# A gated cross-attention and sparse feed-forward block on eight cores: the first pair of heads worked off head by head, with ScalarE normalising the later heads' tokens

## The chip, the cores and the metric

One Trainium2 chip, eight cores. Two cores share one batch of four; each takes every second query (256 of 512) and all 1601 keys. The cores don't exchange anything. The time is that of the slowest core, in microseconds of device time.

## The reference, cut to what matters

```python
# x (4, 512, 512), ctx (4, 1601, 512), 16 heads of 32
x = x + tanh(g_xattn) * mha(layernorm(x), ctx, ctx)   # no projections; key j hidden from query i if j > i + (1601 - 512)
x = x + tanh(g_ffn) * ffn(layernorm(x))
def ffn(x):                                           # inner size 2048
    h = silu(x @ w_gate) * (x @ w_up)
    h = keep the 2 largest |h| of each 4 neighbours
    return h @ w_down
```

## The kernel before, in words

Everything is float32 in value. Scores are made with three products of rounded parts (high, low): keys and queries of a head are stacked on 96 partitions as (hi, hi, lo) against (hi, lo, hi), in `k_stack` and `q_stack`. A 97th row holds ones in the keys and minus the row maximum in the queries, so the score matmul gives the score less the maximum.

The attention goes over eight pairs of heads (u = 0 to 7). For a pair TensorE first makes the score chunks of both heads with queries on partitions (`score_max`, L878, 14 chunks of up to 512 keys, NCH = 7 a head, a ring of three PSUM banks). VectorE reads each chunk's maximum (`read_max`, L673), joins them (`join_max`, L684), TensorE turns the result into a row (`max_row`, L897) and ScalarE copies it into `q_stack` (`copy_row`, L556). Then come 13 key tiles of 128 (the last has 65), two to a step, seven steps: TensorE makes the scores with keys on partitions, both heads side by side in one bank (`score`, L907), adds a mask to tiles 8 to 12 (`hide`, L924), ScalarE takes the exponential (L601), and one step later TensorE multiplies the values, to which a column of ones is joined (`values`, L932; output 33 rows for each head in `ps_o`). The output is copied (`copy_o`, L563), turned (`turn_o`, L947), divided and added to x (`add_attention`, L695) during the next pair. The chunks of the pair after are spread over the steps (CHUNKS_OF, L100 to L110); from u = 2 on the first three chunks of pair u + 2 are done in the last step of pair u (EARLY_CHUNKS). For pair 4, `wait_keys` (L866) makes TensorE wait at the first such chunk for the stacked keys of a later group.

Where the keys come from. Pairs 0 to 3 come already stacked three times (k3): ScalarE rounds a part into `k_stack` (`round_first`, L550), POOL subtracts to get the low part (`split_first`, L332), both in the order of FIRST_PARTS (L323): 9 parts for pairs 0 and 1, 8 for pair 2 (parts 10 to 17), 8 for pair 3. The rounding of parts 10 to 25 stands behind single exponentials: ROUND_AT and ROUND_FIRST (L344), tiles 1 to 8 of pairs 0 and 1. Pairs 4 to 7 come as two groups kT: ScalarE rounds them (`round_k`, L524, at tiles 10 and 12 of pair 1 for the first), POOL makes the low part, and SP fills `k_stack` with twelve DMAs from SBUF to SBUF (`fill_stack`, L378), six of which (two heads) make up what the fifth pair needs.

The order of SP's queue is written by hand (L403 to L428): x and k3 of pairs 0 and 1, values, k3 of pairs 2 and 3 (`load_first`), the fills of the later heads' queries (`fill_queries`), then kT (`load_k`, L367), then four weight loads of 1 MB (`load_w`), then the fills. Each waits in order. `load_k` waits until POOL has subtracted the last part of pair 2:

```python
sp.wait_ge(k3_lo_ready, parts_until(2, 1, SK))                     # L369
QUARTERS = [(0, 512), (512, 1024), (1024, 1024 + MASK_W), (1024 + MASK_W, SKP)]   # L322
```

Before all this, VectorE makes mean and root of each token (`ln_rstd`, L476), normalises the first four heads three times over (`norm_queries`, L508) and, behind the 14 chunks, the other 384 columns (`norm_tokens`, L503, called at L737). TensorE turns those in the first pair's first step (`turn_groups`, L856), ScalarE rounds them (`round_groups`), VectorE makes the low part, and SP's `fill_queries` spreads them. Between the first chunks TensorE does warm matmuls on zeros (`keep_warm`, L959). The feed-forward part follows the attention.

Of the kernel before, what the change touches and what calls it, by code (L numbers as in the profile page):

```python
# [43 lines left out]
def build(nc, SK, x, k3, kT, v, consts, g_xattn, g_ffn, w_gate, w_up, w_down, out):  # L44
# [54 lines left out]
    EARLY_CHUNKS = sum(CHUNKS_AT[JOIN_STEP:])  # L99
    CHUNKS_OF = {}  # L100
    for u in range(PAIRS):
# [25 lines left out]
    with ExitStack() as es, ExitStack() as attention, ExitStack() as ffn:  # L127
# [25 lines left out]
        tmp_s = keep("tmp_s", [P, QT])  # L153
        warm = keep("warm", [P, 512], BF16)
# [20 lines left out]
        oT = att_sb("oT", [64 + VW, SQ])  # L175
        ident_b = att_sb("ident_b", [P, P], BF16)
# [66 lines left out]
        ln_chain = sem("ln_chain")  # L243
        xn_ready = sem("xn_ready")
# [46 lines left out]
        def wait_slot(eng, q):  # L291

            if q >= W_SLOTS:
                kind, j = ORDER[q - W_SLOTS]
                eng.wait_ge(*((gate_ready, 2 * j + 2), (up_ready, 2 * j + 2), (kept_used, j + 1))[kind])
            elif q == EARLY_SLOTS:
                eng.wait_ge(s_ready, KT * PAIRS)
# [9 lines left out]

        def score_bank(u, kt):
# [3 lines left out]
            return ps_s[(KT * u + (kt % 4 if u == PAIRS - 1 else kt)) % 2]  # L312
# [19 lines left out]
        def split_first(eng, i):  # L332
# [17 lines left out]
        SPLIT_Q = {0: range(len(QG_BANKS))}  # L350

        EARLY_PERIOD = PAIRS - EARLY_SLOTS
# [5 lines left out]
        def _(sp):  # L358
# [13 lines left out]
            def load_v(g):  # L372
                if g >= 2:

                    sp.wait_ge(pv_done, KT * (2 * g - 2))
                sp.dma_start(v_ones[:, g % 2, :, :, :], v[g]).then_inc(v_loaded[g % 2], 16)

            def fill_stack(g):  # L378
# [3 lines left out]
                for j in range(HG):  # L382

                    sp.wait_ge(s_ready, KT * (2 * (g - 2) + j // 2 + 1))
# [46 lines left out]
        def _(pool):  # L431
# [28 lines left out]
            pool.tensor_copy(ident_b[:, :], ident)  # L460
            pool.tensor_copy(band_b[:, :, :], band_sb.unsqueeze(1).to_broadcast([P, 2, BAND])).then_inc(masks_ready, 1)
# [54 lines left out]
        def _(act):  # L516
# [39 lines left out]
            def copy_row(u):  # L556

                act.wait_ge(row_ready, u + 1)
# [3 lines left out]

            def copy_o(u):  # L563

                act.wait_ge(pv_done, KT * (u + 1))
                if u >= 1:

                    act.wait_ge(o_turned, u)
                act.activation(oT[:, :], ps_o[u % 2][0:64 + VW, 0:SQ], ACT.Copy).then_inc(o_copied, 1)
# [15 lines left out]
            for i in range(ORDER_Q[0], ORDER_Q[1]):  # L585
                round_first(i)
            round_q(2)
# [4 lines left out]
            copy_row(0)  # L592

            for u in range(PAIRS):
                for kt in range(KT):
                    e, K, q0 = KT * u + kt, key_rows(kt), q_start(kt)
# [560 lines left out]
```

## Time and profile before

| | us |
|---|---|
| median of 3 runs (lowest, highest) | 218.83 (218.81, 222.56) |
| the profiled execution | 218.26 |
| its span, core 3, the slowest | 216.2 |
| spans of cores 0 to 7 | 212.7, 214.8, 212.9, 216.2, 215.7, 212.6, 216.0, 215.7 |
| mean granted clock of cores 0 to 7 | 0.991, 0.984, 0.991, 0.976, 0.976, 0.984, 0.976, 0.976 |

A time in a view is counted from the start of the core's span. PE is TensorE, PEld its weight loads, DVE VectorE, ACT ScalarE, POOL GpSimd, SP SyncE with the DMA queue that it issues. In a timeline the bracket gives the idle time before an instruction and what ended it. Matmuls overlap in the records, so the distance of starts is what a group costs.

### The profile page before, as it was taken

The numbers are of one execution on the slowest core, as the hardware profiler recorded it, in microseconds if no ns is written. First come the engines' busy times: TensorE is split into PE (matmuls) and PEld (weight loads), VectorE is DVE, ScalarE is ACT, GpSimd is POOL, SyncE is SP. The second block draws the span as 40 slices with busy tenths as digits, with TensorE's granted clock in tenths as the row PEclk, the third lists the DMA queues.
The fourth block names the chain that finished last, engine by engine and source line by source line (L and its number), as shares of the span: only waits on it lengthen the run. The fifth ranks groups of instructions, "written<-read, shape, count | busy, mean of one in ns | idle before, by whom it ended". The sixth has DMA issues, their size and how long they took to land.

```text
span 216.2 us, 3755 instructions; the slowest of 8 cores (212.6 to 216.2 us)
## 1 busy us (share of the span) xinstructions
PE 199.0 (92%) x1389; PEld 143.5 (66%) x1389; DVE 134.8 (62%) x342; ACT 127.7 (59%) x252; POOL 70.4 (33%) x58
## 2 busy tenths in 40 slices
PE   5369789999999999999999999999998969999995
PEld 2044355665666656666666655499997959998884
DVE  2758996378675776757666221927397395586723
ACT  2067378686844856658766695129983986953100
POOL 9189959095600050622606344000110110110000
PEclk9967999999999999999999999999999996999999
DMA  5879969599999629940000000996889999398002
GB/s 144 214 211 341 241 175 203 140 280 286 365 271 234 206 46 206 214 164 0 0 3 0 0 3 0 270 303 244 326 164 276 267 221 215 70 199 177 2 0 97
DMA packets 8042, 36.63 MB, mean 169 GB/s; under 512 B 1484, under 2 KB 2892, under 8 KB 5720
## 3 DMA queue, kind: packets, MB, share of 16 engines
q1 hardware_dynamic: 6584, 29.58, 47.3%
q0 software_dynamic: 864, 6.29, 15.0%
q10 hardware_dynamic: 576, 0.53, 1.0%
q8 instruction: 11, 0.18, 0.3%
q14 instruction: 7, 0.06, 0.1%
HBM read 29.74 MB, written 0.52 MB: 140 GB/s over the span
## 4 chain that ended last, share of the span: by engine, by line
PE 69%; DVE 15%; ACT 9%; DMA 4%; issue 1%; SPq 0%
PE ps_o L941 20%; PE ps_max L894 13%; PE ps_s L919 11%; PE ps_o L1064 9%; PE ps_max L1047 5%; DMA k_raw<-k 4%; PE ps_s L1047 4%; ACT w_late_hi L576 3%; DVE xn L505 2%; DVE max_part L682 1%; PE ps_o L962 1%; ACT k_stack L553 1%; DVE kept L804 1%; PE ps_m L903 1%; ACT w_early_hi L576 1%
## 5 line engine op out<-in xcount | busy, mean ns | idle before, releaser
L601 ACT ACTIVATE probs<-ps_s 128x512 f32<-128x512 f32 (+4 forms) x98 | 48.2, 530 | 28.1 <-PE ps_s L929 13.8
L682 DVE TENSOR_REDUCE max_part<-ps_max 128x1 f32<-128x512 f32 (+1 forms) x80 | 49.3, 646 | 20.6 <-PE ps_max L894 20.0
L941 PE MATMUL ps_o<-probs,v_ones 128*33 128x256 f32 (+4 forms) x416 | 48.9, 353 | 0.0
L894 PE MATMUL ps_max<-k_stack,q_stack 96*128 96x512 f32 (+2 forms) x112 | 45.6, 440 | 1.2 <-DVE q_stack L663 0.9
L338 POOL TENSOR_TENSOR k_stack<-k_raw,k_stack 32x512 fp32r<-32x512 f32 (+4 forms) x25 | 31.5, 1284 | 13.8 <-ACT k_stack L553 13.6
L919 PE MATMUL ps_s<-q_stack,k_stack 97*128 97x256 f32 (+1 forms) x196 | 33.0, 286 | 0.1
L941 PEld LDWEIGHTS ps_o<-probs,v_ones 128*33 128x33 f32 (+1 forms) x416 | 19.5, 110 | 19.1 <-issue 4.4
L438 POOL TENSOR_TENSOR w_early_lo<-w_early_raw,w_early_hi 128x512 fp32r<-128x512 f32 x16 | 20.4, 1277 | 33.7 <-ACT w_early_hi L576 33.7
L894 PEld LDWEIGHTS ps_max<-k_stack,q_stack 96*128 96x128 f32 x112 | 20.9, 198 | 15.0 <-issue 4.9
L919 PEld LDWEIGHTS ps_s<-q_stack,k_stack 97*128 97x128 f32 (+1 forms) x196 | 27.7, 185 | 3.5 <-ACT probs L601 1.5
L553 ACT ACTIVATE k_stack<-k_raw 96x512 fp32r<-96x512 f32 (+4 forms) x25 | 15.3, 626 | 8.5 <-DMA k_raw<-k 8.5
L576 ACT ACTIVATE w_early_hi<-w_early_raw 128x512 fp32r<-128x512 f32 x32 | 20.2, 631 | 0.0
L679 DVE CUSTOM_DVE_ANT_0 hidden_out<-ps_max,consts_sb 128x322 f32<-128x322 f32 (+1 forms) x32 | 14.5, 454 | 8.0 <-PE ps_max L894 7.8
L962 PE MATMUL ps_o<-warm 128*128 128x512 bf16 x33 | 13.1, 487 | 2.3 <-DVE ps_o L655 2.3
L445 POOL TENSOR_TENSOR kT_lo<-kT_raw,kT_hi 128x1024 fp32r<-128x1024 f32 (+1 forms) x4 | 7.0, 1763 | 19.8 <-ACT kT_hi L533 19.8
L1047 PE MATMUL ps_max<-xT_hi,w_late_hi 128*128 128x256 f32 x32 | 9.7, 304 | 3.0 <-DVE silu L816 3.0
L474 POOL DMA_DIRECT2D w_early_lo<-w_down x4 | 3.5, 863 | 27.0 <-ACT w_early_lo L579 27.0
L1064 PE MATMUL ps_o<-w_early_lo,kept_hi 128*128 128x512 f32 (+1 forms) x32 | 12.0, 376 | 0.0
L1064 PE MATMUL ps_o<-w_early_hi,kept_hi 128*128 128x512 f32 (+1 forms) x32 | 12.0, 376 | 0.0
L1064 PE MATMUL ps_o<-w_early_hi,kept_lo 128*128 128x512 f32 (+1 forms) x32 | 12.0, 376 | 0.0
L816 DVE SCALAR_TENSOR_TENSOR silu<-silu,ps_max 128x512 f32<-128x512 f32 x8 | 5.5, 686 | 8.5 <-ACT silu L634 8.5
L647 ACT ACTIVATE mag<-hid 128x512 f32<-128x512 f32 x8 | 5.0, 627 | 8.9 <-DVE hid L826 8.9
(129 smaller groups left out, 371.3 us busy)
## 6 DMA issues: line engine op xcount, KB each, us to landing
k_raw<-k SPq DMA_DIRECT2D x8, 600.8 KB, 9.2
w_early_raw<-w_down SPq DMA_DIRECT2D x4, 1024.0 KB, 7.9
w_early_lo<-w_down POOLq DMA_DIRECT2D x4, 1024.0 KB, 9.7
v_ones<-v SPq DMA_DIRECT2D x4, 858.0 KB, 12.0
k_stack<-kT_hi SPq DMA_DIRECT2D x16, 200.2 KB, 4.4
w_early_raw<-w_gate SPq DMA_DIRECT2D x2, 1024.0 KB, 15.1
w_early_raw<-w_up SPq DMA_DIRECT2D x2, 1024.0 KB, 17.8
w_late_raw<-w_gate SPq DMA_DIRECT2D x2, 1024.0 KB, 10.1
```

What stands on the lines that cost most here:

```text
L338: eng.tensor_tensor(lo, k3_raw[2 * HD:3 * HD, r % 2, hh, a:b], lo.bitcast(F32), ALU.subtract).then_inc(k3_lo_ready, 1)
L438: pool.tensor_tensor(lo[:, s], w_raw(q)[:, s], hi[:, s].bitcast(F32), ALU.subtract).then_inc(w_lo_pool, 1)
L553: act.activation(k_stack[0:3 * HD, 2 * r + hh, a:b], k3_raw[:, r % 2, hh, a:b], ACT.Copy).then_inc(k3_hi_ready, 1)
L576: act.activation(hi[:, s], w_raw(q)[:, s], ACT.Copy).then_inc(w_hi_ready, 1)
L601: act.activation(probs[0:K, e % P_RING, :, q0:SQ], score_bank(u, kt)[0:K, :].rearrange("p (h q) -> p h q", h=2)[:, :, q0:SQ], ACT.Exp, sca ...
L682: dve.tensor_reduce(part, bank[:, 0:w], AX.X, ALU.max).then_inc(max_read, 1)
L894: pe.matmul(bank[:, 0:w], q_stack[0:3 * HD, 2 * u + hh, P * t:P * t + P], k_stack[0:3 * HD, slot(2 * u + hh), a:a + w], start=True, stop=T ...
L919: last = pe.matmul(bank[0:K, SQ * hh:SQ * hh + SQ], k_stack[:, slot(h), P * kt:P * kt + K], q_stack[:, h, :], start=hh == 0, stop=hh == 1 ...
L941: last = pe.matmul(ps_o[u % 2][64 * hh:64 * hh + VW, q0:SQ], v_ones[0:K, g % 2, kt, 2 * (u % 2) + hh, 0:VW], probs[0:K, e % P_RING, hh, q0 ...
L962: pe.matmul(bank[:, :], warm[:, 0:P], warm[:, :], start=True, stop=True)
L1047: last = pe.matmul(bank[n % 2][:, SQ * mm:SQ * mm + SQ], w[:, c, 2 * d + mm, :], xx[:, c, :], start=mm == 0 and c == 0 and k == 0, stop=mm ...
L1064: last = pe.matmul(bank[:, 0:b - a], x[:, j, m, P * t:P * t + P], w[:, m, a:b], start=j == first and m == 0 and k == 0, stop=j == JB - 1 a ...
```

## The change

The first pair is worked off as two units, one for each head. A score bank then holds two key tiles of one head instead of one key tile of two heads. Each head's output is gathered in its own bank `ps_o[hh]`, even tiles in rows 0 to 32 and odd tiles in rows 64 to 96; `turn_o(0)` adds the two with a matrix `merge` that POOL makes at the start. Ahead of the first scores stand ten chunks (all seven of head 0 and three of head 1), in the order FIRST_ORDER; the other four and the 14 of pair 1 are spread over the 14 steps. `copy_row_alone`, `copy_o_alone`, `join_alone`, `max_row_alone`, `score_alone`, `values_alone` and `exp_tiles` do for one head what the functions without `alone` do for two. Semaphore counts change with `exp_of`. The turns of the two query groups are in steps 0 and 1 of head 0. ScalarE normalises the 384 later columns (`norm_rest`), two activations that subtract the mean and two that scale, between the roundings of parts 6 and the third query rounding; VectorE makes the negated mean for it. ScalarE rounds six parts of pair 2 in head 1's steps and the last two of pair 2 and all of pair 3 behind tiles 0 to 9 of pair 1.

```diff
+    ALONE = 2
+    UNITS = ALONE + PAIRS - 1
+    FIRST_ORDER = [0, PER_T[0], 1, 2] + list(range(PER_T[0] + 1, NCH)) + list(range(NCH, 2 * NCH))
+    AHEAD = NCH + M_BANKS
+    ALONE_AT = [[1, 1, 1, 1, 2, 2, 1], [2, 2, 2, 2, 1, 0, 0]]
+    ALONE_ROW = (4, JOIN_STEP)
...
-        ROUND_AT = (1, 2, 3, 4, 5, 6, 7, 8)
-        ROUND_FIRST = {((i - AT_START) // len(ROUND_AT), ROUND_AT[(i - AT_START) % len(ROUND_AT)]): i
-                       for i in range(AT_START, len(FIRST_PARTS))}
+        ROUND_AT = (0, 1, 2, 3, 4, 5, 6, 7, 8, 9)
+        ROUND_FIRST = {(1, kt): i for kt, i in zip(ROUND_AT, range(AT_START + 6, len(FIRST_PARTS)))}
...
-        SPLIT_Q = {0: range(len(QG_BANKS))}
+        SPLIT_Q = range(len(QG_BANKS))
+        ROUND_ALONE = {(1, 0): (0,), (1, 1): (1,), (1, 2): (2,), (1, 3): (3,), (1, 5): (4,), (1, 6): (5,)}
...
+            pool.tensor_tensor(merge[:, :], ident[:, 0:VW], ident[:, 64:64 + VW], ALU.add)
...
+            def norm_rest():
+                act.wait_ge(mean_turned, 1)
+                for t in range(QT):
+                    act.activation(xn[:, t, P:D], x_sb[:, t, P:D], ACT.Identity, bias=neg_mean[:, t:t + 1]
+                                   ).then_inc(xn_centred, 1)
+                for t in range(QT):
+                    act.wait_ge(xn_centred, t + 1)
+                    act.activation(xn[:, t, P:D], xn[:, t, P:D], ACT.Copy, scale=root[:, t:t + 1]).then_inc(xn_ready, 1)
...
+            norm_rest()
             round_q(2)
             for i in range(ORDER_Q[1], AT_START):
                 round_first(i)
             act.wait_ge(gates_loaded, 32)
             act.activation(tanhs[:, :], gates[:, :], ACT.Tanh).then_inc(tanh_ready, 1)
-            copy_row(0)
-
-            for u in range(PAIRS):
+            copy_row_alone(0)
+
+            for hh in range(ALONE):
+                for step in range(len(STEPS)):
+                    exp_tiles(hh, step)
+                    if hh == 0 and step in SPLIT_Q:
+                        round_groups(step)
+                    if hh == 1 and step == 1:
+                        copy_o_alone(0)
+                    for i in ROUND_ALONE.get((hh, step), ()):
+                        round_first(AT_START + i)
...
+            for u in range(1, PAIRS):
...
+            dve.tensor_scalar(neg_mean[:, :], mv[:, :, 0], -1.0, None, ALU.mult).then_inc(mean_turned, 1)
             for i in range(2):
                 rest_q(i)
             dve.wait_ge(consts_loaded, 16)
-            for i in range(2 * NCH):
+            for i in FIRST_ORDER[:NCH]:
                 read_max(0, i)
-            join_max(0)
+            join_alone(0)
             rest_q(2)
-            norm_tokens(dve, P, D)
+            for i in FIRST_ORDER[NCH:AHEAD]:
+                read_max(0, i)
...
+            def score_alone(hh, step):
+                e, tiles = exp_alone(hh, step), STEPS[step]
+                if e >= 2:
+                    pe.wait_ge(exp_done, e - 1)
...
+                for i, kt in enumerate(tiles):
+                    K = key_rows(kt)
+                    last = pe.matmul(ps_s[e % 2][0:K, SQ * i:SQ * i + SQ], k_stack[:, slot(hh), P * kt:P * kt + K],
+                                     q_stack[:, hh, :], start=i == 0, stop=kt == tiles[-1] and not hiding,
+                                     skip_group_check=True)
...
+            for hh in range(ALONE):
+                for step in range(len(STEPS)):
+                    if step == 0:
+                        pe.wait_ge(row_copied, hh + 1)
+                    score_alone(hh, step)
+                    if hh == 0 and step in SPLIT_Q:
+                        turn_groups(step)
+                    chunks = CHUNKS_ALONE[hh, step]
+                    for pair, i in chunks[:-1]:
+                        score_max(pair, i)
+                    if step >= 1:
+                        values_alone(hh, step - 1)
+                    elif hh >= 1:
+                        values_alone(hh - 1, len(STEPS) - 1)
+                    for pair, i in chunks[-1:]:
+                        score_max(pair, i)
+                    if step == ALONE_ROW[hh]:
+                        if hh + 1 < ALONE:
+                            max_row_alone(hh + 1)
+                        else:
+                            max_row(1)
```

## Rows read from the trace of the kernel before

**Rows 1.** The page of core 3, part 1.

```profile
PE 199.0 (92%) x1389; PEld 143.5 (66%) x1389; DVE 134.8 (62%) x342; ACT 127.7 (59%) x252; POOL 70.4 (33%) x58
```

**Rows 2.** Timeline of PE, core 3: start, length, instruction, idle before.

```profile
20.40 0.50 PE L894 MATMUL ps_max<-k_stack,q_stack 96*128 96x322 f32 x1
...
25.29 0.70 PE L919 MATMUL ps_s<-q_stack,k_stack 97*128 97x256 f32 x4
...
27.89 0.66 PE L863 MATMUL ps_o<-consts_sb,xn 128*128 128x128 f32 x4 [1.44 <-DVE xn L505]
...
40.88 0.74 PE L919 MATMUL ps_s<-q_stack,k_stack 97*128 97x256 f32 x4
```

**Rows 3.** Timeline of DVE, core 3.

```profile
24.74 3.10 DVE L505 TENSOR_SCALAR xn<-x_sb,mv,root 128x384 f32<-128x384 f32 x2
```

**Rows 4.** Timeline of ACT, core 3.

```profile
17.32 0.57 ACT L539 ACTIVATE q_stack<-ps_o 96x512 fp32r<-96x512 f32 x1
17.80 0.67 ACT L553 ACTIVATE k_stack<-k_raw 96x578 fp32r<-96x578 f32 x1
19.08 1.63 ACT L553 ACTIVATE k_stack<-k_raw 96x1024 fp32r<-96x1024 f32 x2 [0.61 <-DMA k_raw<-k]
...
41.43 1.08 ACT L601 ACTIVATE probs<-ps_s 128x512 f32<-128x512 f32 x2 [0.58 <-PE ps_s L919]
```

**Rows 5.** Chain that ended last, core 3, from 43.0: start, length on the chain.

```profile
43.73 0.99 PE ps_o L941 x8
44.72 0.34 PE ps_max L894
45.07 0.48 PE ps_s L919 x4
```

**Rows 6.** Timeline of POOL, core 3: part 17.

```profile
37.57 0.73 POOL L338 TENSOR_TENSOR k_stack<-k_raw,k_stack 32x256 fp32r<-32x256 f32 x1 [0.18 <-ACT k_stack L553]
```

**Rows 7.** Timeline of SP's queue, core 3: start and length of the issue.

```profile
39.26 1.06 SPq L370 DMA_DIRECT2D kT_raw<-kT  x2
...
43.59 0.62 SPq L401 DMA_DIRECT2D w_early_raw<-w_up  x1
...
58.27 1.18 SPq L386 DMA_DIRECT2D k_stack<-kT_hi  x2
...
62.36 1.03 SPq L386 DMA_DIRECT2D k_stack<-kT_lo  x1
```

**Rows 8.** DMA landings, core 3, issued in 43.4:45, 58.1:58.7, 62.3:63.4: us to landing.

```profile
w_early_raw<-w_up SPq DMA_DIRECT2D x1, 1024.0 KB, 19.9
...
k_stack<-kT_hi SPq DMA_DIRECT2D x1, 200.2 KB, 4.8
...
k_stack<-kT_lo SPq DMA_DIRECT2D x1, 200.2 KB, 5.7
```

**Rows 9.** Timeline of SP's queue, core 0 (two rows) and core 6.

```profile
36.98 1.07 SPq L370 DMA_DIRECT2D kT_raw<-kT  x2
...
39.79 0.47 SPq L401 DMA_DIRECT2D w_early_raw<-w_up  x1
...
37.45 1.07 SPq L370 DMA_DIRECT2D kT_raw<-kT  x2
```

**Rows 10.** DMA landing, core 0, issued in 39.75:40.3.

```profile
w_early_raw<-w_up SPq DMA_DIRECT2D x1, 1024.0 KB, 18.5
```

**Rows 11.** Timeline of PE, third pair's last step, core 3 and core 6.

```profile
68.10 0.71 PE L894 MATMUL ps_max<-k_stack,q_stack 96*128 96x512 f32 x2
...
67.87 0.73 PE L894 MATMUL ps_max<-k_stack,q_stack 96*128 96x512 f32 x2 [0.98 <-DMA k_stack<-kT_lo]
```

**Rows 12.** Core 3, timeline of PE and windows (us, busy, PEclk, DMA share, GB/s).

```profile
178.36 0.36 PE L1047 MATMUL ps_max<-xT_hi,w_late_hi 128*128 128x256 f32 x1 [2.00 <-DVE silu L816]
...
180.00:181.00 1.00, 1.00 (x6) 0.50 0.93 188
...
183.00:184.00 1.00, 1.00 (x9) 0.95 0.98 205
```

More of the change, by code:

```diff
@@ L99, in build @@
     EARLY_CHUNKS = sum(CHUNKS_AT[JOIN_STEP:])
+    ALONE = 2
[4 more added lines that the diff above has]
+    ALONE_ROW = (4, JOIN_STEP)
+    CHUNKS_ALONE = {}
+    left = [(0, i) for i in FIRST_ORDER[AHEAD:]] + [(1, i) for i in range(2 * NCH)]
+    for hh in range(ALONE):
+        for step, some in enumerate(ALONE_AT[hh]):
+            CHUNKS_ALONE[hh, step], left = left[:some], left[some:]
+    assert not left
     CHUNKS_OF = {}
-    for u in range(PAIRS):
+    for u in range(1, PAIRS):
         left = [(u + 1, i) for i in range(EARLY_CHUNKS if u >= 2 else 0, 2 * NCH)] if u + 1 < PAIRS else []
@@ L153, in build @@
         tmp_s = keep("tmp_s", [P, QT])
+        neg_mean = keep("neg_mean", [P, QT])
         warm = keep("warm", [P, 512], BF16)
@@ L691, in join_max, with join_alone @@
                     dve.tensor_reduce(neg_max[:, :, t:t + 1], max_part[:, u % 2, :, first:first + PER_T[t]],
+                                      AX.X, ALU.max, negate=True).then_inc(neg_ready, 1)
+                    first += PER_T[t]
+            def join_alone(hh):
+                dve.wait_ge(max_read, NCH * (hh + 1))
+                first = 0
+                for t in range(QT):
+                    dve.tensor_reduce(neg_max[:, hh, t:t + 1], max_part[:, 0, hh, first:first + PER_T[t]],
                                       AX.X, ALU.max, negate=True).then_inc(neg_ready, 1)
@@ L749, in _ @@
                         read_max(pair, i)
-                    if u == 0 and step in SPLIT_Q:
-                        for n in SPLIT_Q[step]:
-                            rest_groups(n)
             add_attention(PAIRS - 1)
@@ L905, in max_row, with max_row_alone @@
                 last.then_inc(row_ready, 1)
+            def max_row_alone(hh):
+                pe.wait_ge(neg_ready, QT * (hh + 1))
+                if hh == 1:
+                    pe.wait_ge(qg_lo_ready, len(QG_BANKS))
+                for t in range(QT):
+                    at = SQ * hh + P * t
+                    last = pe.matmul(ps_m[3 * HD:3 * HD + 1, at:at + P], neg_max[:, hh, t:t + 1],
+                                     ident_b[:, :], start=True, stop=True)
+                last.then_inc(row_ready, 1)
@@ new lines, in values_alone @@
+            def values_alone(hh, step):
+                e, tiles = exp_alone(hh, step), STEPS[step]
+                pe.wait_ge(exp_done, e + 1)
+                if step == 0:
+                    if hh == 0:
+                        pe.wait_ge(v_loaded[0], 16)
+                    else:
+                        pe.wait_ge(qg_lo_ready, 1)
+                for i, kt in enumerate(tiles):
+                    K, q0 = key_rows(kt), q_start(kt)
+                    last = pe.matmul(ps_o[hh][64 * i:64 * i + VW, q0:SQ], v_ones[0:K, 0, kt, hh, 0:VW],
+                                     probs[0:K, e % P_RING, i, q0:SQ], start=step == 0, stop=kt >= KT - 2,
+                                     skip_group_check=True)
+                last.then_inc(pv_done, 1)
@@ L954, in turn_o @@
                 for t in range(QT):
+                    if u == 0:
+                        for hh, o in enumerate((oT_first, oT)):
+                            at = P * t + 64 * hh
+                            last = pe.matmul(ps_m[:, at:at + VW], o[:, P * t:P * t + P], merge[0:64 + VW, :],
+                                             start=True, stop=True)
+                        continue
                     last = pe.transpose(ps_m[:, P * t:P * t + 64 + VW], oT[:, P * t:P * t + P],
@@ L996, in _ @@
                         score_max(pair, i)
-                    if u == 0 and step in SPLIT_Q:
-                        for n in SPLIT_Q[step]:
-                            turn_groups(n)
-                    if step == TURN_O_STEP and u >= 1:
+                    if step == TURN_O_STEP:
                         turn_o(u - 1)
```

147 lines of the change are left out of this document (103 added, 44 removed).

## Prediction

> **What bounds the kernel now.** I read the page first: TensorE is busy 92% of the span [rows 1], so what counts is where TensorE waits and what would keep it waiting later. Its instructions in order of time came second. In them the first pair's scores start at 25.29; after them TensorE stands idle for 1.44 us until the normalised tokens arrive (27.89), and the second pair's scores start at 40.88 [rows 2]. The idle time belongs to two VectorE instructions of 3.10 us together [rows 3]. ScalarE's instructions came third: behind the 1024-wide rounding that ends at 17.3 it has only short work, and the row copy comes late [rows 4]. Fourth I read the DMA queue and the landings, since everything from the fifth pair on uses keys that arrive late [rows 7, 8]. There the reader is to see a chain with no slack: on core 3 the last key DMA that the fifth pair's first score chunk needs lands at 62.36 + 5.7 = 68.06, and that chunk starts at 68.10 [rows 8, 11]; on core 6 TensorE already waits 0.98 us for the same DMA [rows 11]. Up to that point the kernel is bound by TensorE, at that point by DMA as well.
>
> Times below are those of the profiled core 3, span 216.2 us; the execution took 218.26, so 2.06 lie around the span. It is 0.6 below the median of 218.83. I sum against 218.26.
>
> **Step 1: the first row comes earlier.** Only 10 of 14 chunks stand before it. The tenth runs at 20.40 to 20.9 [rows 2], so TensorE could send the first head's row at about 21.1, with four warm matmuls to 22.0. VectorE has read the seven chunks of head 0 by 20.1 and then joins, so it isn't late. The new VectorE instruction (two elements, mean negated) is bounded by 0 and by 1.55, the mean of one of the two tensor_scalars of [rows 3]; I take 0.2, and even 1.3 would stay behind the ScalarE chain that now decides. That chain: ScalarE is free at 17.32. Four activations of 384 columns come first. The nearest rows are 512 columns in 0.57 and 578 in 0.67, and one after the other they start 0.48 apart [rows 4]; for 384 I take 0.41 each (between 0.3 and 0.6), plus 0.2 for waits in between: 19.2. Then the third query rounding 0.5, the roundings of 578, 1024 and 578 columns 0.6 and 1.6, tanh 0.2, and a row copy of 256 elements 0.4 (an estimate, below the 0.57 of 512): 22.5. The DMA that let the 1024-wide one start at 19.08 is no limit any more. First scores at 22.6 instead of 25.29: 2.7 us gained. Bounds: 22.0 if the activations are cheap, 23.4 if each takes 0.6.
>
> **Step 2: the first pair's own length.** Before: 40.88 - 25.29 = 15.59, of it 1.44 idle, so 14.15 of work. The idle goes, as the tokens are ready at 19.2. Four chunks come in (512 + 512 + 322 + 256 columns). One cycle of TensorE reads as: values 0.99, chunk behind them 0.34, scores 0.48 [rows 5]. The values are followed by a loss of about 0.12: 0.34 for a 512-wide chunk whose columns take 0.22. So the chunks cost 1602/512 x 0.22 = 0.69, and 14 short cycles instead of 7 add 7 x 0.12 = 0.85. Five more mask matmuls, two more turns: 0.2. ScalarE gets 18 exponentials for 13 and gives two roundings to the next pair; in a step of 1.15 us it has one exponential (0.5) and one rounding (0.5 or less), VectorE at most two reads of 0.6. Both fit, hidden beside TensorE; if the cover fails, each step costs up to 0.3. Sum 15.9: the second pair starts at 38.5 instead of 40.9. So far 2.4 us gained. Bounds: 37.5 and 40.5.
>
> **Step 3: a DMA issue moves behind later work.** This decides. SP issues the loads of kT, and behind them four weight loads of 1 MB, once POOL has subtracted part 17 (the last of the third pair). Before, that part is done at 37.57 + 0.73 = 38.3 [rows 6], 2.6 before the second pair starts; SP is then still issuing query DMAs and kT goes at 39.26 [rows 7]. Now the last two parts of the third pair are rounded by ScalarE inside the second pair, behind its first and second exponential. From the second pair's start S: first exponentials at 41.43 - 40.88 = 0.55 [rows 2, 4], two of them 1.0, the rounding of 322 columns, the copy of the output and the rounding of 256 columns 0.3 to 0.4 each (by the 0.48 of 512), POOL 0.1 + 0.73. So kT is issued at S + 3.4 (from 2.9 to 4), about 42.0, though S itself is earlier: 2.7 us later in time, and 5 us later against the work.
>
> What does it delay? The queue is served in order and nearly full: the fourth weight load, issued at 43.59, lands 19.9 later at 63.5, that is 24.2 after kT's issue, and the first key fill, issued at 58.27, lands at 63.1, just as those weights do [rows 7, 8]. The sixth fill lands at 68.06, 4.6 after the weights. On core 0 the weights take 39.79 + 18.5 - 36.98 = 21.3 [rows 9, 10]. The fills themselves are issued at S + 17.4 as now (ScalarE's rounding of kT at tiles 10 and 12 isn't late: kT has 9 us, and landings of it take less), but they stand behind weights that land at 42.0 + 24.2 = 66.2. The sixth fill lands at 66.2 + 4.6 = 70.8 (67.9 with core 0's 21.3). TensorE comes to that chunk at S + (68.10 - 40.88) = 65.7. It waits about 5 us. The chunk starts 2.7 us later than before.
>
> **Step 4: the clock.** A wait of 2.00 us before 178.36 is followed by a granted clock of 0.50 in 180 to 181 and by full speed again in 183 to 184 [rows 12]: some 3.3 us at 1.2 GHz, 1.6 us lost. A wait of 5 us will do the same at least; I take 1.6 (0 to 3.3).
>
> Everything behind hangs on TensorE and shifts along. Sum: 218.26 + 2.7 + 1.6 = 222.6; I forecast **222.5 us**, 1.7% above the median. The gain of steps 1 and 2 is all spent in the wait.
>
> **A page against this.** The fill that lands with the weights issued 15 us before it [rows 7, 8] shows service in order. The Trainium skill, DMA: Bandwidth & Descriptors, section "Queues, rings and completion order", says that completion is not first-in first-out for one issuing engine, since a copy runs on up to 16 rings and a later one may be done earlier. By that the fills might overtake the weights; it is the first rival.
>
> **Rivals.**
> A, the gain survives: the fills aren't held up by the weights, or the weights drain faster once the queue starts empty. Then the sixth fill lands S + 27.2 as now, TensorE doesn't wait and 2.4 us are won: 215.9; on core 6 its 0.98 of waiting is there as before. For it: fills take 4.8 to 5.7 us from issue to landing whether weights are in front or not [rows 8]. Against it: the matched landings at 63.1 and 63.5. It needs the weights to land before about 61, in 19 us from kT's issue; core 0's 21.3 is the best row. A page says that it may be so, a row doesn't. 0.17.
> B, a short wait: weights as fast as core 0's, the sixth fill at 67.9, wait 2.2 us and a clock loss of 0 to 1.6: 218.1 to 219.7. 0.25.
> C, longer: on core 6 kT is issued at 37.45 and the sixth fill frees TensorE at 67.87, 30.4 later [rows 9, 11]; so here at 72.4, with the clock low for two such stretches, 3.3: 218.26 + 4.3 + 3.3 = 225.9; from 70.8 + 0.6 on this passes 2%. 0.2.
> D, the short cycles don't hide their exponentials: 14 x 0.3 = 4 us more in the first pair. S is 42.5, kT goes at 46, the fill at 74.8: 226. 0.05.
> E, the change does not do what it says, the row copy stays late since the four activations and three roundings stand ahead of it (first scores after 24): then S is 40, the fill 72.3, 224. 0.05.
> My forecast has 0.28.
>
> **How the numbers follow.** Faster by over 2% (below 214.45) needs A and the lower bounds of steps 1 and 2 together: 0.05. Slower by over 2% (above 223.2): C, D, E and a share of the forecast's upper half: 0.36. The rest 0.59. 2% is about what a measurement of this kernel tells from no change. The range reaches from A to C: 215.8 to 225.5. The likeliest case has 220.5 to 224 for itself.
>
> **What would show it.** Right: first scores near 22.6 and no idle before the turns of the query groups; the second pair's scores near 38.5; kT issued near 42; a wait of TensorE of some 5 us for a kT_lo fill in the third pair's last step, near 66 to 71, and a clock of 0.50 behind it. Wrong: kT issued before 40; no wait for k_stack near 66; weights landed by 61; first scores later than 24; a second pair that starts after 40.

## The result, and the profile after

The changed kernel takes 228.96 us (median of 4 runs, 227.69 to 230.11), the kernel before 218.82: a ratio of 1.047 (95% interval 1.039 to 1.055). I had forecast 222.5 and at most 225.5. The direction was right; the size was off by more than the whole forecast loss. Ratios, here and below, leave out the executions in which one die ran longer at a lower clock or that lay over 1.5% above the fastest of the same kernel, while medians and lowest and highest times take in all of them.

Spans of three of the eight cores after the change, with the mean granted clock; the profile that follows is that of core 7, the slowest (the profiled execution took 229.61):

```profile
core 3: 227.3 us, clock 0.955
...
core 6: 217.7 us, clock 0.976
core 7: 227.7 us, clock 0.940
```

Timeline of PE, core 7 (it answers to [rows 2] and [rows 11]):

```profile
23.27 0.59 PE L1038 MATMUL ps_s<-q_stack,k_stack 97*128 97x256 f32 x2
...
34.03 0.63 PE L1061 MATMUL ps_o<-probs,v_ones 128*33 128x256 f32 x4
34.59 0.50 PE L1004 MATMUL ps_max<-k_stack,q_stack 96*128 96x512 f32 x1
34.92 0.40 PE L1038 MATMUL ps_s<-q_stack,k_stack 97*128 97x256 f32 x2
35.16 0.31 PE L1004 MATMUL ps_max<-k_stack,q_stack 96*128 96x322 f32 x1
...
40.99 0.74 PE L1078 MATMUL ps_s<-q_stack,k_stack 97*128 97x256 f32 x4
...
74.94 1.22 PE L1004 MATMUL ps_max<-k_stack,q_stack 96*128 96x512 f32 x2 [6.30 <-DMA k_stack<-kT_lo]
```

The idle time of [rows 2] is gone and the first scores come earlier, yet the second pair starts at 40.99, where core 3 had 40.88. And there is a wait of 6.30 us where [rows 11] had at most 0.98. All eight cores have it, from 2.66 (core 6) to 6.30 us. On core 3, from which the forecast was made, the first scores are at 22.42, the second pair's at 41.55 and the wait is 6.13. Over the eight cores, the median first scores moved from 24.4 to 22.3, the median second pair's scores from 39.5 to 40.3.

SP's queue on core 7 (to [rows 7]), and below it the time to landing of the fourth weight load and of the sixth fill (to [rows 8]):

```profile
44.60 0.83 SPq L402 DMA_DIRECT2D kT_raw<-kT  x2
...
48.44 0.60 SPq L433 DMA_DIRECT2D w_early_raw<-w_up  x1
...
58.92 1.19 SPq L418 DMA_DIRECT2D k_stack<-kT_hi  x2
...
62.03 0.57 SPq L418 DMA_DIRECT2D k_stack<-kT_lo  x1
```

```profile
w_early_raw<-w_up SPq DMA_DIRECT2D x1, 1024.0 KB, 21.5
...
k_stack<-kT_lo SPq DMA_DIRECT2D x1, 200.2 KB, 12.9
```

kT is issued 3.6 us after the second pair's scores, the weights are in at 48.44 + 21.5 = 69.9, the sixth fill at 62.03 + 12.9 = 74.9, and TensorE starts at 74.94. That is the chain of step 3, link by link. The fill took 5.7 us from issue to landing in [rows 8] and takes 12.9 here.

Windows of core 7 (us, busy time of PE, PEld, DVE, ACT and POOL, granted clock, DMA share, GB/s; to [rows 12]):

```profile
70.00:75.00 5.00, 0.06 (x1) 0.06 (x1) 0.00 (x0) 0.00 (x0) 0.00 (x0) 0.69 1.03 238
75.00:80.00 5.00, 5.00 (x22) 3.19 (x23) 2.73 (x6) 1.34 (x3) 0.00 (x0) 0.50 0.90 233
80.00:85.00 5.00, 5.00 (x20) 3.08 (x19) 1.92 (x5) 1.84 (x5) 0.00 (x0) 0.50 0.03 11
85.00:90.00 5.00, 5.00 (x37) 2.98 (x38) 3.49 (x10) 3.50 (x6) 3.21 (x2) 0.95 0.01 3
```

Ten microseconds of work run at half clock behind the wait: 5 us lost. So the 11.5 us between this span (227.7) and that of before (216.2) are 6.8 from the later chunk (74.94 against 68.10) and about 4.7 of clock. The clock falls on seven of the eight cores, for 7 to 14 us; on core 6, whose wait of 2.66 us is the shortest, it stays at 1.00 throughout, and its span is 217.7.

VectorE and ScalarE around the new instructions, core 7 (ScalarE's answer to [rows 4]):

```profile
12.75 1.39 DVE L824 TENSOR_SCALAR neg_mean<-mv 128x2 f32<-128x2 f32 x1
14.17 0.75 DVE L748 TENSOR_TENSOR q_stack<-ps_s,q_stack 32x256 fp32r<-32x256 f32 x2
```

```profile
16.96 1.10 ACT L617 ACTIVATE xn<-x_sb,neg_mean 128x384 f32<-128x384 f32 x2
17.97 1.11 ACT L621 ACTIVATE xn<-xn,root 128x384 f32<-128x384 f32 x2
...
22.69 0.38 ACT L599 ACTIVATE q_stack<-ps_m 1x256 fp32r<-1x256 f32 x1 [0.94 <-PE ps_m L1025]
```

The two-element instruction takes 1.39 us, during POOL's subtraction, and the first score chunk waits behind it. ScalarE's normalising takes 2.0 us, and on this core ScalarE then waits for TensorE's row.

**Where the first pair's time went.** Distances of starts in PE's timeline, added up by kind, from the pair's first scores to the next pair's:

| kind of matmul | before, core 3 | after, core 7 |
|---|---|---|
| scores | 3.53 in 7 groups | 3.67 in 14 |
| score chunks | 3.80: 14 in 10 groups | 5.47: 18 in 18 |
| values | 5.46 in 6 groups | 6.72 in 13 |
| turns, rows | 0.94 | 1.17 |
| masks | 0.42 | 0.69 |
| sum without idle time | 14.15 | 17.72 |

The four added chunks have 1602 columns, 0.69 us as forecast. The other 1.0 us of the chunk line is 8 more groups of about 0.125 each; the values have 7 more groups and 1.26 us more. I had counted one such loss for a cycle; there are two. The other cores of before have the same sum without idle time (14.16 to 14.22), and seven of the eight cores of after have 17.59 to 17.73; core 3 has 19.13, with a clock of 0.50 in 24 to 26.

### The profile page after: what moved, and what is told of

It reads as the page before. It is cut to its first block, busy times and chain, and to the rows that moved or that the text cites. A ratio compares the mean times of both kernels' runs of the same rounds, so it can differ in the third digit from the quotient of the medians.

```text
span 227.7 us, 3792 instructions; the slowest of 8 cores (217.7 to 227.7 us)
## 1 busy us (share of the span) xinstructions
PE 206.9 (91%) x1396; PEld 147.2 (65%) x1396; DVE 134.1 (59%) x343; ACT 131.5 (58%) x263; POOL 70.6 (31%) x59
## 4 chain that ended last, share of the span: by engine, by line
PE 64%; DVE 13%; ACT 8%; DMA 8%; POOL 2%; issue 2%; SPq 1%; ACTq 0%
PE ps_o L1099 15%; PE ps_max L1004 13%; PE ps_o L1245 9%; PE ps_s L1078 8%; DMA k_stack<-kT_lo 6%; PE ps_max L1228 4%; PE ps_s L1228 4%; PE ps_o L1061 3%; ACT w_late_hi L645 3%; DMA x_sb<-x 3%; PE ps_o L1126 2%; POOL kT_lo L477 2%; PE ps_s L1038 2%; SPq L418 1%; DVE xn L545 1%
## 5 line engine op out<-in xcount | busy, mean ns | idle before, releaser
L768 DVE TENSOR_REDUCE max_part<-ps_max 128x1 f32<-128x512 f32 (+1 forms) x80 | 49.6, 647 | 31.2 <-PE ps_max L1004 30.3
L686 ACT ACTIVATE probs<-ps_s 128x512 f32<-128x512 f32 (+4 forms) x85 | 41.6, 531 | 34.9 <-PE ps_s L1078 22.2
L1004 PE MATMUL ps_max<-k_stack,q_stack 96*128 96x512 f32 (+2 forms) x112 | 48.8, 464 | 8.4 <-DMA k_stack<-kT_lo 6.3
L1099 PE MATMUL ps_o<-probs,v_ones 128*33 128x256 f32 (+4 forms) x364 | 44.3, 363 | 0.0
L1004 PEld LDWEIGHTS ps_max<-k_stack,q_stack 96*128 96x128 f32 x112 | 22.2, 208 | 24.8 <-issue 8.0
L1078 PE MATMUL ps_s<-q_stack,k_stack 97*128 97x256 f32 (+1 forms) x170 | 29.9, 295 | 0.2
L1099 PEld LDWEIGHTS ps_o<-probs,v_ones 128*33 128x33 f32 (+1 forms) x364 | 17.5, 113 | 17.9 <-issue 4.3
L1078 PEld LDWEIGHTS ps_s<-q_stack,k_stack 97*128 97x128 f32 (+1 forms) x170 | 25.4, 195 | 3.4 <-ACT probs L686 1.5
L1126 PE MATMUL ps_o<-warm 128*128 128x512 bf16 x29 | 12.6, 541 | 2.3 <-DVE ps_o L740 2.3
```

The costliest lines, as they stand in the source:

```text
L686: act.activation(probs[0:K, e % P_RING, :, q0:SQ], score_bank(u, kt)[0:K, :].rearrange("p (h q) -> p h q", h=2)[:, :, q0:SQ], ACT.Exp, sca ...
L768: dve.tensor_reduce(part, bank[:, 0:w], AX.X, ALU.max).then_inc(max_read, 1)
L1004: pe.matmul(bank[:, 0:w], q_stack[0:3 * HD, 2 * u + hh, P * t:P * t + P], k_stack[0:3 * HD, slot(2 * u + hh), a:a + w], start=True, stop=T ...
L1078: last = pe.matmul(bank[0:K, SQ * hh:SQ * hh + SQ], k_stack[:, slot(h), P * kt:P * kt + K], q_stack[:, h, :], start=hh == 0, stop=hh == 1 ...
L1099: last = pe.matmul(unit_bank(u)[64 * hh:64 * hh + VW, q0:SQ], v_ones[0:K, g % 2, kt, 2 * (u % 2) + hh, 0:VW], probs[0:K, e % P_RING, hh, q ...
L1126: pe.matmul(bank[:, :], warm[:, 0:P], warm[:, :], start=True, stop=True)
```

## The experiments

The kernel before ran beside each batch; a ratio is to those runs. Four runs first, to part the causes of the loss.

**1. Key parts early.** POOL's and ScalarE's last parts of pair 2 go back into the first pair, so kT isn't held back.

```diff
-        ROUND_AT = (0, 1, 2, 3, 4, 5, 6, 7, 8, 9)
-        ROUND_FIRST = {(1, kt): i for kt, i in zip(ROUND_AT, range(AT_START + 6, len(FIRST_PARTS)))}
+        ROUND_AT = (1, 2, 3, 4, 5, 6, 7, 8)
+        ROUND_FIRST = {(1, kt): i for kt, i in zip(ROUND_AT, range(AT_START + 8, len(FIRST_PARTS)))}
-        ROUND_ALONE = {(1, 0): (0,), (1, 1): (1,), (1, 2): (2,), (1, 3): (3,), (1, 5): (4,), (1, 6): (5,)}
+        ROUND_ALONE = {(0, 5): (0,), (0, 6): (1,), (1, 0): (2,), (1, 1): (3,), (1, 2): (4,), (1, 3): (5,), (1, 4): (6,), (1, 5): (7,)}
```

> The changed kernel with all eight parts of the third pair rounded inside the first pair (steps 5 and 6 of head 0, steps 0 to 5 of head 1) and those of the fourth behind tiles 1 to 8 of the second pair, as before. Theory (the late issue of kT and of the weights behind it): kT is issued near 38 to 39 instead of 44.6, the sixth key fill lands some 29 later at 67 to 68, TensorE's wait falls from 6.3 to 2 us or less, the clock stays up; about 218 to 220. Rival (the head by head cycles cost the time): only 1 us or less is won, 227 to 229. Rival (the wait comes from the rounding and subtracting of kT, not from its load): the wait stays above 4 us, 225 or more.

Measured: 224.88 us (222.77 to 230.78), ratio 1.025 (1.018 to 1.031). kT goes 0.06 us after the second pair's scores. SP's queue and PE at the third pair's last step, core 7:

```profile
40.61 0.83 SPq L402 DMA_DIRECT2D kT_raw<-kT  x2
```

```profile
69.10 0.74 PE L1004 MATMUL ps_max<-k_stack,q_stack 96*128 96x512 f32 x2 [1.05 <-DMA k_stack<-kT_lo]
```

Four of the eight cores still wait 0.9 to 2.9 us there; behind the longest wait alone (core 1, 2.85) the clock falls. So, as long as all four weight loads stand in front of the fills, the move of the rounding costs about half of the loss; with kT issued right at the second pair's start the queue is still too full.

**2. All weights behind the fills.** The four weight loads are issued behind the first group's twelve fills and its values instead of ahead of them.

```diff
-            for q in range(EARLY_SLOTS):
-                load_w(q)
             for g in range(FIRST // 2, G):
                 fill_stack(g)
                 load_v(g)
+                if g == FIRST // 2:
+                    for q in range(EARLY_SLOTS):
+                        load_w(q)
```

> The changed kernel with the four early weight loads issued behind the first twelve key fills instead of ahead of them; kT is as late as in the changed kernel. Theory (the fills stand behind 4 MB of weights in one queue): the fills land 3 to 4.5 us after their issue instead of 9 to 13, the sixth near 67 although kT is issued near 44, TensorE waits 1 us or less at it and the clock stays up; 217.5 to 220. Rival (the fills may overtake the weights, so the order doesn't matter): landings and wait stay, 227 to 229. Rival (kT itself lands too late): the fills are issued late in any order and at least 3 us of wait stay, about 224.

Measured: ratio 1.006 (1.001 to 1.011), but from four of its ten runs; all ten lie between 218.22 and 231.18, median 223.59, and what lengthened the long ones wasn't traced. In the profiled one (219.72) there is no wait for keys between 60 and 75 on any core, and the clock is 1.00 there. On two cores a wait of 0.8 to 1.1 us appears near 96, for the next group's fills, which now stand behind the weights (0.35 and 0.44 on two more).

**3. The same edit in the kernel before.**

> The kernel before with the four early weight loads issued behind the first twelve key fills. Theory: the waits of 0.3 to 1.0 us that cores 1, 4, 6 and 7 show for the sixth fill go, nothing else moves; 0.3 to 1 us faster than before, 217.8 to 218.5, unless the weights now come too late for their rounding in the fifth pair. Rival (that DMA is no limit in the kernel before): no change, 218.8.

Measured: 225.16 us (222.55 to 235.88), too scattered for a ratio. The theory's waits for the sixth fill are gone on every core, but the time is worse. The late weights hit the next group harder than in run 2: five cores wait 0.8 to 2.4 us near 96, as core 4:

```profile
96.80 0.74 PE L895 MATMUL ps_max<-k_stack,q_stack 96*128 96x512 f32 x2 [2.40 <-DMA k_stack<-kT_lo]
```

As a control it fails: it trades one wait for another, and this trade may not be all that lengthened the runs. Run 11 is the control that works.

**4. Warm matmuls in the wait.** 26 warm matmuls in the bank of the chunk, ahead of the wait for pair 4's keys; nothing comes earlier.

```diff
+                if u == FIRST and i == 0:
+                    pe.wait_ge(max_read, c - M_BANKS + 1)
+                    keep_warm(ps_max[c % M_BANKS], 26)
                 wait_keys(u, i)
```

> The changed kernel with 26 matmuls on zeros (about 5.5 us at full clock) ahead of the wait for the fifth pair's keys, into the bank that this chunk uses. The wait is not shorter, only filled. Theory (a wait of 6 us costs another 5 us in a low clock behind it): the granted clock stays 1.0 between 70 and 86, the slowest core wins 4 to 5 us, 224 to 225; cores with a wait below 5.5 us lose a little of it. Rival (the clock falls whatever TensorE does, or costs nothing): 228 to 230.

Measured: 224.24 us, ratio 1.029 (1.023 to 1.034), 4.7 us less than the changed kernel. PE and two windows of core 7:

```profile
68.42 5.77 PE L1129 MATMUL ps_max<-warm 128*128 128x512 bf16 x26
74.17 0.73 PE L1007 MATMUL ps_max<-k_stack,q_stack 96*128 96x512 f32 x2
```

```profile
70.00:75.00 5.00, 5.00 (x26) 2.15 (x26) 0.29 (x1) 0.00 (x0) 0.00 (x0) 1.00 1.01 232
75.00:80.00 5.00, 5.00 (x41) 3.39 (x39) 4.12 (x10) 2.89 (x6) 0.00 (x0) 1.00 0.92 239
```

The chunk starts about as late as before the edit (74.17), and the clock stays at full. From the chunk's start to the end of the span core 7 takes 148.1 us (222.3 - 74.17) where it took 152.8 (227.7 - 74.94). This isolates the term of step 4: 4.6 to 4.7 us, not 1.6.

Four runs on the terms of steps 1 and 2 and on a cure.

**5. The negated mean later**, behind VectorE's two writes of query parts (`rest_q`).

> The changed kernel, with VectorE's new instruction (the mean negated) moved behind the two writes of the first query parts into q_stack. Theory: on cores 1, 4 and 7 the first score chunk waited 2.1 to 2.45 us for these writes, and 1.39 us of it was the new instruction, which ran beside POOL's subtraction. So the first chunk starts up to 1.4 us earlier there, the first scores 0.5 to 1 us earlier (22.3 to 22.8 on core 7 instead of 23.27), the second pair's scores by as much, and the wait at the third pair's last step is only 0 to 1 us shorter: 227.5 to 228.5 us, ratio 1.04. Rival: it costs nothing, since ScalarE's normalising, which waits for the negated mean, then comes later and the row copy with it: first scores where they were (23.3 on core 7) and 229 us.

Measured: 227.95 us, ratio 1.039 (1.032 to 1.047). Median first scores 21.7 instead of 22.3. VectorE of core 7:

```profile
12.88 0.84 DVE L748 TENSOR_TENSOR q_stack<-ps_s,q_stack 32x256 fp32r<-32x256 f32 x2 [1.36 <-ACT q_stack L572]
13.75 0.17 DVE L826 TENSOR_SCALAR neg_mean<-mv 128x2 f32<-128x2 f32 x1
```

The instruction takes 0.17 us there, an eighth of what it took. That the 1.39 were a wait for POOL and no work is what the Trainium skill, SBUF — State Buffer, section "Who interferes with whom", lets one expect: a tensor_scalar can enter a mode that takes the port pair shared with GpSimd, and the one that comes second blocks. The 1.39 agrees with that: POOL subtracts from 10.18 to 17.82. But the 0.17 fell inside POOL's subtractions too (11.26 to 17.66), so the overlap alone doesn't decide; that the 1.39 were a wait, and what spared the second one, isn't shown. The whole time moved by 1.0 us, inside the two intervals' overlap.

**6. VectorE normalises again**, behind its reads of the first ten chunks; the four activations and the negated mean are gone, the order head by head stays.

> The changed kernel with the part of the change on ScalarE undone: VectorE normalises the later heads' tokens as before (3.1 us in two instructions), behind its reads of the first ten chunks; the first pair is still worked off head by head. Theory: ScalarE is free 2.0 us earlier, but the first scores gain less, 0.5 to 1.5 us (21 to 22.5), since TensorE's own ten chunks and the row then come last; the turns of the query groups then wait for VectorE until about 25, 2 to 3 us of idle. The second pair's scores come 1 to 1.5 us later than in the changed kernel (41.5 to 42.5 in the median core, not 40.4), so the keys' loads and the sixth fill do too: 230 to 232 us, ratio 1.055. Rival: the ScalarE part is worth nothing (its 2.0 us on the path cancel the wait that it removes): second pair's scores at 40.4 and 229 us.

Measured: 239.23 us (236.84 to 244.35), far worse than either expectation (no ratio). The first scores come earlier (19.4 to 22.4), the turns wait as foreseen. What follows was not foreseen. PE and windows of core 2 (us, busy PE, granted clock, DMA share, GB/s):

```profile
26.17 1.11 PE L972 MATMUL ps_o<-consts_sb,xn 128*128 128x128 f32 x4 [4.25 <-DVE xn L538]
```

```profile
24.00:26.00 2.00, 0.00 (x0) 0.85 0.92 199
26.00:28.00 2.00, 1.83 (x8) 0.50 0.69 157
...
32.00:36.00 4.00, 4.00 (x17) 0.50 0.47 102
...
52.00:56.00 4.00, 4.00 (x23) 0.50 0.00 0
56.00:60.00 4.00, 3.93 (x25) 0.99 0.01 2
```

The clock falls in the wait and stays at 1.2 GHz through the whole first pair, though TensorE is busy all the time by the records; the second pair starts at 56.06. Cores 3, 4 and 7 do the same (51.9, 56.3, 53.8), while the other four are back at full clock within 7 us, after waits as long. Even where the clock comes back soon, the first pair lasts 21.0 us or more, where it took 17.6 to 17.7. So with the order head by head, ScalarE's share of the change is needed if VectorE's two instructions stand where this run has them: it takes away a wait of 1.7 to 4.3 us. Another place for them wasn't tried.

**7. Two chunks together.** All chunks of a step ahead of its values.

```diff
-                    for pair, i in chunks[:-1]:
+                    for pair, i in chunks:
                         score_max(pair, i)
...
-                    for pair, i in chunks[-1:]:
-                        score_max(pair, i)
```

> The changed kernel with the score chunks of a step of the first pair all ahead of its values, so that where a step has two they stand together (six times) instead of on either side of the values. Theory: what the first pair costs more than I had summed is a fixed 0.11 us for each change of TensorE from one kind of matmul to another: a 512-wide chunk takes 0.22 behind another chunk and 0.33 behind anything else. Six changes fewer take 0.66 us: from the first scores to the second pair's scores 16.9 to 17.1 us instead of 17.6 to 17.7, in all 228.2 us. Rival: the loss lies in the wait for the exponentials, for which the chunk behind the values was the cover: 17.7 us or more with idle time ahead of the values.

Measured: 227.63 us, ratio 1.037 (1.031 to 1.044); the first pair lasts 17.5 to 17.6 us instead of 17.6 to 17.7 (19.1 on core 3 of the changed kernel, whose clock was at 0.50 in 24 to 26). Theory and rival both fell. PE, core 3:

```profile
32.02 0.63 PE L1004 MATMUL ps_max<-k_stack,q_stack 96*128 96x512 f32 x2
32.57 0.63 PE L1061 MATMUL ps_o<-probs,v_ones 128*33 128x256 f32 x4
33.13 0.50 PE L1038 MATMUL ps_s<-q_stack,k_stack 97*128 97x256 f32 x2
33.47 0.55 PE L1004 MATMUL ps_max<-k_stack,q_stack 96*128 96x322 f32 x2
```

There is no idle time ahead of the values, so the rival is out. Two chunks together do take 0.55 (0.33 + 0.22), and the chunks in all 4.92 instead of 5.47. But the scores now stand behind the values and take 33.47 - 33.13 = 0.34, where behind a chunk they took 0.24 (34.92 to 35.16 above): 4.3 instead of 3.7 in all. The loss belongs to whatever comes behind the values, and to the chunk behind the scores; a cycle has both, however the chunks are laid. By this count it goes down with fewer cycles, which wasn't tried.

**8. Half of the weights later**, with the edits of 1 and 5: two weight loads ahead of the first fills, two behind.

```diff
-            for q in range(EARLY_SLOTS):
+            for q in range(EARLY_SLOTS // 2):
                 load_w(q)
             for g in range(FIRST // 2, G):
                 fill_stack(g)
                 load_v(g)
+                if g == FIRST // 2:
+                    for q in range(EARLY_SLOTS // 2, EARLY_SLOTS):
+                        load_w(q)
```

> The changed kernel with three edits: POOL's and ScalarE's last key parts of the third pair inside the first pair (so that kT's load isn't held back), the negated mean later, and only two of the four early weight loads ahead of the first key fills, the other two behind them. Theory: kT goes at the second pair's scores plus 0.1, near 39.5; the two weights have landed by 55, so the fills, issued from 57, meet an empty queue and the sixth lands near 66.5, before TensorE comes for it (second pair's scores + 27.1 = 66.7): no wait above 0.5 us in the third pair on any core, clock 1.00 from 62 to 92; the fills of the next group are not held up either. Since the second pair's scores come no earlier than before (39.5 in the median core), what is left to gain is the wait of core 6 and the four chunks that no longer stand behind: 215.5 to 218, ratio 0.985 to 0.997. Rival: as with all four weights behind, some fills of the next group land late (0.8 to 1.1 us of wait near 96) and the time is that of the kernel before or a little over, 218.5 to 220, ratio 1.00 to 1.006.

Measured: 217.11 us, ratio 0.990 (0.984 to 0.997): the theory's range. Of all versions it is the only one whose interval lies below 1, and the gain is under 2%. No core waits for keys, the clock is 1.00 from 62 to 105. One of its six runs took 229.42; its profile has core 5 at half clock through the first pair, after a wait ahead of the first scores:

```profile
21.50 0.48 PE L1041 MATMUL ps_s<-q_stack,k_stack 97*128 97x256 f32 x2 [1.63 <-ACT q_stack L602]
```

```profile
28.00:32.00 4.00, 4.00 (x16) 0.50 1.02 237
```

Three runs to say which of the edits did it, and one on the wait ahead of the first scores.

**9. The changed kernel with half of the weights later, alone.**

> The changed kernel with one edit: two of the four early weight loads behind the first two key fills. kT still goes late, at the second pair's scores plus 3.6. Theory: the queue's length decides, not kT's issue: two weights issued from 44 land by about 60, the fills issued from 58 meet an almost empty queue, the sixth lands near 67, the wait in the third pair is 0 to 1 us on the cores that are late and the clock stays at 1.00 from 62 to 92: 218 to 220 us, ratio 1.000 to 1.006, that is 0.01 above the version with all three edits, by the first scores that come 0.5 to 1 us later. Rival: kT's late issue still costs, a wait of 2 us or more in the third pair and a clock of 0.5 behind it: 222 to 225 us.

Measured: ratio 1.001 (0.999 to 1.003), 218.42 us: the theory holds. One of its twelve runs took 232.48 and has no profile. Its core 7 is a twin of the one above: kT at 44.59 (44.60 there), the sixth fill at 62.75 (62.03 there). SP's queue, the landing of that fill, and PE:

```profile
44.59 0.82 SPq L402 DMA_DIRECT2D kT_raw<-kT  x2
...
62.75 0.99 SPq L418 DMA_DIRECT2D k_stack<-kT_lo  x1
```

```profile
k_stack<-kT_lo SPq DMA_DIRECT2D x1, 200.2 KB, 4.3
```

```profile
68.46 0.71 PE L1007 MATMUL ps_max<-k_stack,q_stack 96*128 96x512 f32 x2
```

kT goes as late as in the changed kernel, the fill takes 4.3 us to landing instead of 12.9, and there is no wait. The late kT is harmless by itself; it hurts while four weight loads stand between it and the fills.

**10. The edits of 1 and 5 without that on the weights.**

> The version with three edits without the one on the weights (key parts early and negated mean later only; four weight loads ahead of the fills). Theory: kT goes at the second pair's scores plus 0.1, near 39.5, as in the kernel before; weights land 21 to 24.5 later, at 61 to 64, and the sixth fill 4.6 behind them, at 65.6 to 68.6, against TensorE's 66.7: waits of 0 to 2 us, a clock of 0.5 behind the longer ones: 219 to 223 us, ratio 1.005 to 1.02. Rival: the late mean gains nothing over the version with the key parts alone (ratio 1.025), 223.5 to 225.

Measured: 226.91 us (223.14 to 231.60), ratio 1.029 (1.021 to 1.037), above the theory's range and not to be told from run 1. Six cores wait 0.9 to 2.2 us for the fills. The profiled execution (228.45) has, like run 8's, a core at half clock through the first pair: core 1, after a wait of 2.15 us ahead of the first scores; core 2 waited 2.83 there and was back at full clock within 4 us. The later mean is worth nothing that can be seen while the queue is full.

**11. The kernel before with half of the weights later.**

> The kernel before, with one edit: two of the four early weight loads behind the first two key fills instead of ahead of them. Theory: the time of the kernel before is set in part by the keys' wait (0.98 us on core 6) and clock dips that follow waits; with the queue empty no core waits for keys in the third pair, and little else changes: 216.5 to 218.5 us, ratio 0.990 to 1.000. If so, the 0.99 that the changed kernel reached with three edits belongs to the queue, and the order head by head and ScalarE's normalising are worth 0 to 0.5% on top. Rival: the edit does nothing or harm in the kernel before (0.8 to 2.4 us of wait near 96, as with all four weights behind), 218.7 to 223 us, ratio 1.00 to 1.02, and the gain belongs to the change.

Measured: ratio 1.000 (0.996 to 1.004), 217.81 us; no core waits for keys. It lies where theory and rival meet: the edit doesn't move the kernel's time, though all twelve of its runs lie between 216.87 and 219.87, and the 29 of the kernel before beside it between 217.07 and 235.59. Whether the keys' wait is behind that spread wasn't traced. Here and in run 9 the edit on the weights alone gives no gain over the kernel before; only run 8, which has the edits of 1 and 5 as well, shows one. But run 8 ran in another batch and on another chip than runs 9 to 12 (217.1 against 218.4 and 217.8), and its version was not repeated there. So that it takes all three edits isn't shown, and how much of this one per cent belongs to the order head by head stays open.

**12. Run 8 with six more warm matmuls** between the first head's row and its scores.

> The version with three edits (key parts early, negated mean later, half of the weights behind the fills) with six more warm matmuls between the first head's row and its scores (1.3 us at full clock). There TensorE waited 1.0 to 1.8 us for ScalarE's row copy on five cores, and on one (core 5, 1.63 us) the granted clock went to 0.50 and stayed there through the whole first pair: 29 us for it instead of 17.5. Theory: it is this wait that lets the clock fall, so with it covered no core runs the first pair at half clock; the first scores come 0 to 0.5 us later; the median is 216.8 to 217.8 and no run lies above 220. Rival: the fall doesn't hang on this wait; one run in six is again near 229, and the warm matmuls only delay the first scores: 217.5 to 218.

Measured: 218.55 us, ratio 1.001 (0.999 to 1.003). All 12 runs lie between 217.82 and 219.20: none is as long as one with the half-clock pair, as the theory had it; but only one run in six had it in run 8, so that the warm matmuls prevent it is likely and not shown. The median lies above theory and rival, 1.4 us above run 8, though in another batch; the median first scores are at 22.6, in run 8 at 21.7. PE of core 2:

```profile
21.08 2.33 PE L1129 MATMUL ps_o<-warm 128*128 128x512 bf16 x10
23.06 0.59 PE L1041 MATMUL ps_s<-q_stack,k_stack 97*128 97x256 f32 x2
```

ScalarE had copied the row by 22.01 there; the scores start at 23.06. The warm matmuls overshoot by a microsecond there.

## Why the prediction was wrong, point by point

**Step 1 held, but for one term.** First scores forecast at 22.6, measured 22.4 on core 3 and 21.5 to 23.8 over all cores. Inside it one term was mis-sized: the negated mean, 0.2 and "even 1.3 would stay behind the ScalarE chain". It took 1.39 on core 7, where ScalarE then waited 0.94 for the row: it was not behind. Run 5, in another batch, puts it at about 0.6 us in the median.

**Step 2 is the first step that failed: its sum was too small.** Forecast 15.9 for the first pair, measured 17.7. The term is "14 short cycles instead of 7 add 7 x 0.12 = 0.85". Doubling the cycles brings a loss with each further group of values and with each further group of chunks, 1.26 and 1.0 us where I had 0.85 in all, and 0.5 for masks, rows and turns where I had 0.2, and 0.14 for the scores: 1.8 us more than forecast. I took the loss from one row [rows 5] and didn't count in how many places of a cycle it occurs. So no gain of 2.4 us reached the second pair; it starts 0.9 later in the median. A second pair that starts after 40 was one of the signs of being wrong that I had named. Every later step took over this error.

**Step 3 was right as a mechanism, each link a little longer.** kT at S + 3.6 (forecast 3.4); weights 25.3 us behind it (24.2); the sixth fill 5.0 behind those (4.6). With S at 41.0 instead of 38.5 the fill lands at 74.9 instead of 70.8. From kT's issue to the fill's landing it is 30.3 us where I had summed 28.8. Run 9 shows the queue as the cause, run 1 the share of the late kT. Rival A was wrong, since the fills were held up. The first one took 9.1 us and landed at 68.0, 1.9 us ahead of the fourth weight load, which had been issued 10.5 us before it; the sixth came 5 us behind that load.

By the Trainium skill, DMA: Bandwidth & Descriptors, section "Queues, rings and completion order", completion is not first-in first-out for one issuing engine; the 1.9 us agree, and they were far too little to save the gain.

**Step 4 is the second step that failed.** "1.6 (0 to 3.3)" became 4.7 (run 4). I took the price from the one wait of 2.00 us in [rows 12]; the longer wait was followed by ten microseconds of work at half clock, not three. The 4.7 is no fixed price either: behind core 6's wait of 2.66 us the clock didn't fall at all.

On core 7 the miss adds up: 222.6 + 4.1 (fill at 74.9, not 70.8) + 3.1 (clock) = 229.8, measured 229.61. Of the 4.1, step 1 has 0.7 (first scores at 23.3), step 2 has 1.8, and the links of step 3 have the rest, about 1.6. In the figure the nearest rivals were D (226) and C (225.9), each with a part of what came. D had a longer first pair and the fill at 74.8, but by exponentials that aren't hidden, and PE has no idle time in that pair. C had 30.4 us from kT to the fill, which came, and no later start.

## What to carry to other kernels

Where a step is cut into more, shorter steps, add up the start-to-start distances of one cycle by kind of matmul, and charge the loss at every place where the rows show one, not once a cycle. When a DMA queue is full up to the moment its last transfer is needed, ask of each edit what it puts ahead of that transfer; here taking half of the bulk loads out from in front was worth more than issuing everything earlier. Price a wait of TensorE with the clock behind it, as a range, and cover with warm matmuls a wait that can't be removed.

## What the runs showed of the hardware that I had not expected

- After a wait in front of or early in the first pair, the clock stayed at half for 27 to 37 us of unbroken work by the records: on four cores of run 6 (waits of 1.7 to 4.3 us) and one each of runs 8 (1.63) and 10 (2.15). The other four cores of run 6, with waits of 1.7 to 4.1 us at the same place, were back at full within 7 us. What decides between them is open.
- Behind the third pair's wait the changed kernel had half clock for 7 to 14 us on seven cores (waits of 2.8 to 6.3 us), and on core 6 (2.66) none. In run 10 the clock fell behind waits of 1.1 to 2.2 us on four cores, and not behind 0.9 and 1.7 on two. So the length of the wait alone doesn't decide.
- A VectorE instruction on two elements for each partition took 1.39 us in one place and 0.17 us in another, both inside POOL's subtractions.
- A chunk of 512 columns took 0.33 us behind scores or values, and 0.22 behind another chunk (0.55 for two, less 0.33); two scores of 256 took 0.34 behind values and 0.24 behind a chunk. Why wasn't tried.
